# Group 0's q and k rows by on-chip DMAs, its maxima spread over V's pieces

## The diff under test

Units 0 to 3 no longer store group 0's rows to DRAM: from each part, DMAs copy those 32 partitions straight into the stack rows of group 0, as often as the stack holds them (12 DMAs a unit in the place of a reload; all other rows are stored and loaded as before). `rest` has two buffers. DVE does unit 3's third part after `products(4)`, and GpSimd's late third parts count on a semaphore of their own. ScalarE does `upper(1, t)` before `part1(0)`. Four memsets of GpSimd move from ahead of the units to behind them. Maxima begin after the fourth piece of V, and all 42 items are spread over the pieces. The stores of the second and third parts of units 6 and 7 go behind the loads of group 2's stacks.

```diff
+DIRECT_ROWS = [[(0, 48, 80), (16, 64), (32,)], [(0, 16, 32), (48, 64), (80,)]]
+DIRECT_COPIES = 2 * sum(len(rows) for parts in DIRECT_ROWS for rows in parts)
...
+    def copy_part(s, eng, which, tc, part, rows):
+        to = (s.q, s.k)[which][0]
+        for row in DIRECT_ROWS[which][part]:
+            for half in range(2):
+                at = row + half * s.z.HALF
+                eng.dma_start(to[at:at + s.z.HALF, tc].rearrange("p h t -> p (h t)"),
+                              rows[:, half, :]).then_inc(s.s_loaded[0][tc], DMA)
     def loaded(s, eng, g, tc):
-        eng.wait_ge(s.s_loaded[g % RING][tc], DMA * STACK_LOADS * (g // RING + 1))
+        first = DIRECT_COPIES if g % RING == 0 else STACK_LOADS
+        eng.wait_ge(s.s_loaded[g % RING][tc], DMA * (first + STACK_LOADS * (g // RING)))
...
-        rest = wraw[0][:, 0:2 * z.CT].rearrange("p (e t) -> p e t", e=2)
+        rests = [wraw[0][:, 0:2 * z.CT].rearrange("p (e t) -> p e t", e=2), sb("rest_odd", [P, 2, z.CT], F32)]
...
-        EARLY_CUTS = CUTS // 4
-        MAX_CUTS = [(row_max.turn_at[0, 0] - 5) * max(0, n - EARLY_CUTS) // (CUTS - EARLY_CUTS) for n in range(CUTS + 1)]
+        EARLY_CUTS = CUTS // 8
+        MAX_CUTS = [row_max.before * max(0, n - EARLY_CUTS) // (CUTS - EARLY_CUTS) for n in range(CUTS + 1)]
+        DIRECT = NU
+        GROUP_ROWS = P // z.GH
...
+            skip = 1 if n < DIRECT else 0
             for half in range(2):
-                dst = to[g:g + z.GH, part, half].rearrange("g e h t -> g (e h) t")
-                eng.dma_start(dst, parts[n % HOMES][:, part, half, :]).then_inc(s_put[n % HOMES], DMA)
+                dst = to[g + skip:g + z.GH, part, half].rearrange("g e h t -> g (e h) t")
+                eng.dma_start(dst, parts[n % HOMES][skip * GROUP_ROWS:, part, half, :]).then_inc(s_put[n % HOMES], DMA)
...
+            def copy_first_group(n):
+                i, u = UNITS[n]
+                ready = (s_p1, s_p2, s_p3)
+                for part in range(3):
+                    sp.wait_ge(ready[part], n + 1)
+                    if u < z.SG:
+                        sp.wait_ge(s_xn, z.TT)
+                    else:
+                        sp.wait_ge(s_tr, z.KT)
+                    stacks.copy_part(sp, u // z.SG, i, part, parts[n % HOMES][0:GROUP_ROWS, part])
...
-            for n in range(NU - 1):
-                store_parts(n)
-            load_first_stacks(0, 0)
-            store_parts(NU - 1)
-            load_first_stacks(0, 1)
-            store_parts(NU)
+            copy_first_group(0)
+            store_parts(sp, 0)
+            for n in range(1, DIRECT):
+                copy_first_group(n)
+            store_parts(sp, 1)
+            store_parts(sp, 2)
             load_first_stacks(1, 0)
-            store_parts(NU + 1)
+            store_parts(sp, 3)
+            store_parts(sp, 4)
             load_first_stacks(1, 1)
-            for n in range(NU + 2, len(UNITS)):
-                store_parts(n)
+            store_parts(sp, 5)
...                                   # rest_of on GpSimd
-                wait(pool, s_p3, n)
+                part3_done(pool, n - 2)
...                                   # GpSimd ahead of the units
-            for n in range(2):
-                pool.memset(values.group[n][:, :, :, z.HD:], 1.0).then_inc(values.s_ones, 1)
-            pool.wait_ge(values.s_ones, 2)
-            pool.memset(stacks.k[1][z.ROWS:, :, :, :], 1.0).then_inc(stacks.s_ones, 1)
-            pool.wait_ge(stacks.s_ones, 1)
...                                   # and behind them
             pool.wait_ge(s_tr, z.KT)
-            pool.wait_ge(s_p3, len(UNITS))
-            pool.memset(stacks.k[0][z.ROWS:, :, :, :], 1.0).then_inc(stacks.s_ones, 1)
-            pool.wait_ge(stacks.s_ones, 2)
+            part3_done(pool, LAST)
+            for n in range(2):
+                pool.memset(values.group[n][:, :, :, z.HD:], 1.0).then_inc(values.s_ones, 1)
+            pool.wait_ge(values.s_ones, 2)
+            for n in range(2):
+                pool.memset(stacks.k[n][z.ROWS:, :, :, :], 1.0).then_inc(stacks.s_ones, 1)
+                pool.wait_ge(stacks.s_ones, n + 1)
...                                   # part1 on ScalarE
+                if HOMES <= n < HOMES + DIRECT:
+                    stacks.loaded(act, 0, UNITS[n - HOMES][0])
...                                   # ScalarE's order
             for n in range(len(UNITS)):
-                part1(n)
                 if n == 0:
                     for t in range(z.TT):
                         upper(1, t)
+                part1(n)
...
             for n in range(z.KT):
                 store_v(n)
-            row_max.load_rows(act, 0, 0)
+                if n == z.KT - 3:
+                    row_max.load_rows(act, 0, 0)
             row_max.load_rows(act, 0, 1)
...                                   # VectorE, behind products(n)
-                if 2 <= n <= SOON or n > SOON + 2:
+                if 2 <= n <= SOON + 1 or n > SOON + 2:
                     part3(dve, n - 2)
-                if n == SOON:
-
+                if n == SOON + 1:
                     part3(dve, n - 1)
-                    part3(dve, n)
...                                   # SyncE in the attention phase
                 if g == 0:
-                    load_stacks(2, 0)
-                if g + 2 < z.G:
+                    for tc in range(z.NC):
+                        load_stacks(2, tc)
+                        store_parts(sp, 2 * z.NU - z.NC + tc)
+                elif g + 2 < z.G:
                     load_stacks(g + 2, 1)
```

More of the change, by code:

```diff
@@ L460, in layer_kernel @@
         block = keep.enter_context(nc.Block())
-        project_phase(nc, z, c, x, w_in, rope, stacks, row_max, values, block, sem)
+        store_parts = project_phase(nc, z, c, x, w_in, rope, stacks, row_max, values, block, sem)
         stacks.third(sb)
@@ L472, in layer_kernel @@
         singles = [keep.enter_context(nc.psum_tensor(f"bank{n}", [P, z.CT], F32)) for n in range(4, 8)]
-        attention_phase(nc, z, c, x, (w_o, down_t, w_org, up, wq, keys_t), stacks, row_max, values, finish, pairs, singles, block, sem)
+        attention_phase(nc, z, c, x, (w_o, down_t, w_org, up, wq, keys_t), stacks, row_max, values, finish, pairs, singles, block, sem,
+                        store_parts)
         banks = [pair[:, n] for pair in pairs for n in range(2)] + [bank[:, :] for bank in singles]
@@ L533, in project_phase @@
         s_p3 = sem("part3_ready")
+        s_p3_late = sem("late_part3_ready")
         s_put = stacks.s_put
@@ L558, in store_part, with part3_done, store_parts @@
             g = i * z.G + u % z.SG * z.GH
+            skip = 1 if n < DIRECT else 0
             for half in range(2):
-                dst = to[g:g + z.GH, part, half].rearrange("g e h t -> g (e h) t")
-                eng.dma_start(dst, parts[n % HOMES][:, part, half, :]).then_inc(s_put[n % HOMES], DMA)
+                dst = to[g + skip:g + z.GH, part, half].rearrange("g e h t -> g (e h) t")
+                eng.dma_start(dst, parts[n % HOMES][skip * GROUP_ROWS:, part, half, :]).then_inc(s_put[n % HOMES], DMA)
+        def part3_done(eng, n):
+            if n >= POOL_PART3:
+                eng.wait_ge(s_p3_late, n - POOL_PART3 + 1)
+            elif n >= 0:
+                eng.wait_ge(s_p3, n + 1)
+        def store_parts(sp, n):
+            sp.wait_ge(s_p2, n + 1)
+            store_part(sp, n, 1)
+            part3_done(sp, n)
+            store_part(sp, n, 2)
         @block.sync
@@ L575, in load_table @@
                 sp.dma_start(table[:, i], rope[i]).then_inc(s_table[i], DMA)
[L577 to L581, removed]
+            def copy_first_group(n):
[8 more added lines that the diff above has]
+                    stacks.copy_part(sp, u // z.SG, i, part, parts[n % HOMES][0:GROUP_ROWS, part])
             def load_first_stacks(g, tc):
                 sp.wait_ge(s_xn, z.KT)
-                sp.wait_ge(s_tr, z.KT)
                 for n in range(NU // z.SG * tc, NU // z.SG * (tc + 1)):
@@ L617, in part3 @@
             eng.wait_ge(s_p2, n + 1)
-            eng.tensor_tensor(parts[n % HOMES][:, 2], rest[:, :, :], parts[n % HOMES][:, 1], ALU.subtract).then_inc(s_p3, 1)
+            eng.tensor_tensor(parts[n % HOMES][:, 2], rests[n % 2][:, :, :], parts[n % HOMES][:, 1],
+                              ALU.subtract).then_inc(s_p3_late if n >= POOL_PART3 else s_p3, 1)
         def turned(i, t):
@@ L656, in rest_of @@
                         pool.wait_ge(s_wlo[section], z.DC)
-                wait(pool, s_p3, n)
+                part3_done(pool, n - 2)
                 pool.wait_ge(s_p1, n + 1)
-                pool.tensor_tensor(rest[:, :, :], rot[:, n % 2], parts[n % HOMES][:, 0], ALU.subtract).then_inc(s_rest, 1)
+                pool.tensor_tensor(rests[n % 2][:, :, :], rot[:, n % 2], parts[n % HOMES][:, 0], ALU.subtract).then_inc(s_rest, 1)
                 if n >= POOL_PART3:
@@ L711, in part2 @@
```

(5 more changed lines are left out.)

## The computation

```python
x = hidden_states                                    # (2, 1024, 512), float32
q, k, v = (layernorm(x) @ w for w in (wq, wk, wv))   # as 32 heads of 16
q = q * cos + rotate_half(q) * sin                   # the same for k
scores = einsum('bhqd,bhkd->bhqk', q, k) / sqrt(16)  # causal mask
x = x + einsum('bhqk,bhkd->bhqd', softmax(scores), v).reshape(2, 1024, 512) @ wo
x = x + ffn(layernorm(x))
```

## The kernel as it stood

| | before |
|---|---|
| time, median of two runs | 434.95 us |
| profiled execution: time | 434.05 us |
| profiled execution: span of its slowest core, core 2 | 432.3 us |
| spans of the 8 cores | 422.8 to 432.3 us |
| mean granted TensorE clock, core 2 | 0.886 |
| PE busy in the span | 387.8 us (90%) |
| DVE busy | 290.2 us (67%) |
| ACT busy | 211.4 us (49%) |
| POOL busy | 133.9 us (31%) |

### One profiled run, no edit

One profiled execution on the slowest core, in us unless ns is written; L12 is line 12 of the kernel. 1 busy time (PEld: TensorE's weight loads), 2 busy tenths in 40 slices (PEclk: granted clock), 3 DMA queues, 4 the chain that ended last, 5 costly groups with the idle time before them and its releaser, 6 DMA issues.

```text
span 432.3 us, 6294 instructions; the slowest of 8 cores (422.8 to 432.3 us)
## 1 busy us (share of the span) xinstructions
PE 387.8 (90%) x2290; PEld 203.6 (47%) x2290; DVE 290.2 (67%) x541; ACT 211.4 (49%) x338; POOL 133.9 (31%) x142
## 2 busy tenths in 40 slices
PE   0876996999899999999899999999999899879796
PEld 0765874877324333333344343343434233358684
DVE  4675745622696777898798888878978632339842
ACT  1524222222105555566666666966766767420831
POOL 1864556675301102202602112923025240200000
PEclk9986886888755888899999999999999999989959
DMA  7910223233325842123232233134101122700001
GB/s 212 327 43 26 65 94 127 93 106 123 114 90 153 228 127 84 67 48 79 86 96 78 91 99 118 47 86 124 52 5 51 54 97 64 180 4 0 2 1 49
DMA packets 21491, 38.79 MB, mean 90 GB/s; under 512 B 4564, under 2 KB 11220, under 8 KB 21460
## 3 DMA queue, kind: packets, MB, share of 16 engines
q1 hardware_dynamic: 18804, 36.16, 28.2%
q10 hardware_dynamic: 2656, 2.23, 1.7%
HBM read 27.64 MB, written 10.60 MB: 88 GB/s over the span
## 4 chain that ended last, share of the span: by engine, by line
PE 67%; DVE 10%; issue 5%; ACT 4%; DMA 2%; POOL 2%; ACTq 0%; POOLq 0%; DVEq 0%
PE bank L1107 16%; PE bank_pair L1090 14%; PE bank L207 12%; DVE row_max L239 3%; DVE row_max_early_keys L239 3%; PE pu L70 3%; PE bank L214 3%; PE pu L71 3%; PE pu L72 3%; DMA q_stack<-neg_rows 2%; ACT probs L1036 2%; PE bank_pair L70 2%; PE bank_pair L72 2%; PE bank_pair L71 2%; POOL w_in L660 1%
## 5 line engine op out<-in xcount | busy, mean ns | idle before, releaser
L1036 ACT ACTIVATE probs<-bank_pair 128x1024 f32<-128x1024 f32 (+1 forms) x192 | 148.3, 811 | 82.8 <-PE bank_pair L1090 80.8
L239 DVE TENSOR_REDUCE row_max<-bank 128x1 f32<-128x384 f32 (+3 forms) x152 | 92.2, 637 | 26.3 <-PE bank L214 25.2
L998 POOL TENSOR_SCALAR_AFFINE_SELECT probs<-probs 128x512 f32<-128x512 f32 x64 | 41.4, 647 | 191.0 <-ACT probs L1036 191.0
L1090 PE MATMUL bank_pair<-q_stack,k_stack 98*128 98x512 bf16 (+3 forms) x384 | 96.7, 340 | 3.4 <-ACT probs L1036 1.7
L207 PE MATMUL bank<-k_stack,q_stack 96*128 96x512 bf16 (+3 forms) x330 | 94.8, 344 | 0.9 <-DVE row_max_early_keys L239 0.7
L1107 PE MATMUL bank<-probs,v_group 128*32 128x512 f32 (+3 forms) x768 | 84.1, 511 | 3.1 <-ACT out_raw L943 3.1
L239 DVE TENSOR_REDUCE row_max_early_keys<-bank 128x1 f32<-128x512 f32 x112 | 71.6, 685 | 12.0 <-PE bank L207 11.3
L1090 PEld LDWEIGHTS bank_pair<-q_stack,k_stack 98*128 98x128 bf16 x384 | 31.1, 100 | 56.4 <-ACT probs L1036 24.1
L207 PEld LDWEIGHTS bank<-k_stack,q_stack 96*128 96x128 bf16 x330 | 31.1, 100 | 49.8 <-DVE row_max_early_keys L239 15.2
L214 PE MATMUL bank<-causal,ident_b 128*128 128x128 bf16 (+2 forms) x152 | 38.5, 253 | 0.0
L70 PE MATMUL pu<-xhi,whi 128*128 128x512 f32 x60 | 27.6, 460 | 11.7 <-DVE xlo L777 6.5
(11 more groups left out here) (205 smaller groups left out, 503.2 us busy)
## 6 DMA issues: line engine op xcount, KB each, us to landing
out_by_group<-out_raw SPq DMA_DIRECT2D x7, 512.0 KB, 4.1
w_in<-in_w_in SPq DMA_DIRECT2D x12, 256.0 KB, 8.7
q_stack<-q_parts SPq DMA_DIRECT2D x16, 192.0 KB
k_stack<-k_parts SPq DMA_DIRECT2D x16, 192.0 KB
q_stack<-in_x SPq DMA_DIRECT2D x8, 256.0 KB, 7.2
q_stack<-q_parts SPq DMA_DIRECT2D x16, 128.0 KB
k_stack<-k_parts SPq DMA_DIRECT2D x16, 128.0 KB
values<-in_x SPq DMA_DIRECT2D x1, 2048.0 KB, 18.7
```

What stands on the lines that cost most here:

```text
L239: dve.reduce_max(to, bank[:, 0:heads * width].rearrange("p (h k) -> p h k", h=heads), AX.X).then_inc(s.s_taken, 1)
L998: pool.affine_select(out=t, in_=t, compare_op=ALU.is_ge, fill=0.0, base=0, pattern=[[0, z.GH], [1, P]], channel_multiplier=-1).then_inc(s_ ...
L1036: act.activation(probs[step % RING][:, 2 * pair:2 * pair + 2, 0:w], st[pair][:, :, 0:w], ACT.Exp, scale=z.HD ** -0.5).then_inc(s_exp, 1)
L1090: mm = pe.matmul(st[pair][:, h % 2, 0:z.CT - q0(step)], ks[g % RING][0:z.ROWS + MP, kb // z.TT, h, kb % z.TT * P:(kb % z.TT + 1) * P], qs[ ...
```

## Forecast, written ahead of the run

The prediction took VectorE to bound the kernel from V's last piece to attention's start. Its terms, 9 + 3 + 4 + 2 = 18 us, gave 417 us; one microsecond off the gain for overlap made 418 us, range 409 to 429 us.

## Timing with the edit

Change in run time: -1.8%.

The kernel after the change takes 426.74 us (median of 11 runs, 423.31 to 457.8) against 434.35 us (10 runs, 429.88 to 438.38). The ratio is 0.9821, with a 95% interval of 0.9779 to 0.9863. That is 7.6 us; the forecast was 17 us. On two more chips the same pair gave 0.9729 (0.9619 to 0.984) and 0.9809 (0.9759 to 0.9859). The ratios are of fast runs alone and leave out slow ones, such as the one at 457.8 us, in which four cores ran at a mean clock of 0.80.

The account below looks back on a forecast made before the run.

Parts of the forecast that it names:

- are SyncE's work and lie beside the units: Before attention: the 48 small copies cost the units nothing; stacks ready some microseconds before the first maximum needs them.
- strongest way to a slower kernel: Copies queue behind unit 3's late third part, holding back group 0's first maxima, units 5 to 7 and V: about 440 us.
- Maxima among V's pieces, 9 us: V's last piece to attention: VectorE-bound stretch of some 18 us goes, 8 to 9 us of TensorE work moves into V's.
- TensorE's waits for products behind unit 3's third part and for the second chunk's lower half, 4 + 2 us: Before V: new order and second rest buffer cut a 5.3 us wait by about 4, ScalarE's upper half first saves about 2.
- A higher clock in attention's first microseconds, 3 us: Attention's first ten to fifteen microseconds, at clock 0.50 before, run at a higher clock: another 3 us, less sure.
- The later stages unchanged: Later stages of the kernel: claimed unchanged, with no term in the sum.

## Review

### Why the prediction was right in direction and twice too large

The forecast was 418 us, 17 below before; measured were 426.7 and 434.4, a gain of 7.6 us (ratio 0.9821, 0.9779 to 0.9863). The step that failed was that the 48 small copies "are SyncE's work and lie beside the units". They don't. SyncE's queue issues one after the other at about 0.72 us each, and the stores of unit 1, whose buffer unit 6 uses again, stand behind all of them. ScalarE waited 19.8 us for those stores and TensorE stood idle for 17.6 us (75.5 to 93.1 us). With half of the copies issued by ScalarE, TensorE's wait fell from 17.8 to 10.0 us and the time from 426.0 to 416.5. The forecast's own strongest way to a slower kernel named this mechanism, copies that hold back the buffers of units 5 to 7, but priced it as an unlikely end, and not as a term of the sum.

The Trainium skill, in "DMA: Bandwidth & Descriptors", section "Anatomy of one DMA — SWDGE (gpsimd) path", says that DMA engines don't wait on semaphores and that any such wait is on the issuing sequencer before dispatch. The traces agree in what it makes of the order in a queue: the four stores went out at 79.3 us behind the copies, at 59.9 when they stood in front of the copies of units 2 and 3, so their data were ready by then.

Point by point:

- *Maxima among V's pieces, 9 us.* Right up to the first scores: with the maxima alone put back behind V they came 10 us later. At the end of the kernel it was some 5.5 us.
- *TensorE's waits for products behind unit 3's third part and for the second chunk's lower half, 4 + 2 us.* Right mechanism, priced too low. The two waits fell from 5.3 and 6.5 us to 1.6 and 2.0, 8.2 us together, and the projection of q and k ended 14 us earlier, part of it by the clock (0.74 before and 1.00 after, on the slowest cores from 20 to 70 us). On cores with a mean clock of 0.951 it ended at 81.0 us before and 66.9 to 69.5 after; there the two waits had been 7.8 and 7.3 us. The orders did this: without the copies it ended at 67 to 70 too.
- *A higher clock in attention's first microseconds, 3 us.* The clock was 1.00 and not 0.50 from 130 to 140 us. But attention as a whole took as long as before, 244 us on the slowest core, as the changed kernel meets a hole of TensorE from 160 us on (next point).
- *The later stages unchanged.* Wrong, and the change has its second stall there. The stores of units 6 and 7 went ahead of the six weights' loads, which began at 143 to 147 us instead of 136 to 140, while group 0's output store comes 2 us earlier on cores at the higher clock. The loads of 2.8 MB then met the small loads of row maxima and that store: it landed after 14.7 to 17.3 us, and TensorE was busy for 17.6 to 21.2 of the 25 us from 160 on such cores. With the weights' loads alone moved behind that store, it landed after 4.7 to 6.0 us, TensorE was busy for 22.5 to 23.7, and the time was 421.6 us. But the hole is not the change's alone. The slowest core of the kernel before doesn't show it (busy for 24.6 of 25 us, the store landed after 3.5): its clock was at 0.82, and its store went out at 175 us instead of 162. Two cores of the kernel before at 0.951 and 0.943 were busy for 21.8 and 22.4, with the store landing after 13.5 and 11.5. From first to last score these two took 239 us, the changed kernel 241 to 245 and with the weights moved 236 or 237. So the change made attention 2 to 6 us longer at that clock, and moving the weights gave some 3 us more than the change had lost. The kernel before with the weights moved was not run.

**The main cause.** At the higher clock the change gains nothing: what it saves, the stall of TensorE behind SyncE's queue takes back almost whole, and the larger hole in attention the rest. Cores whose mean granted clock is 0.925 or more have median spans of 415.4 to 417.3 us before (four sets of 10 to 119 cores, on three chips) and 417.1 to 417.7 us after (three sets of 26 to 78). Eight runs of the kernel before in which no core was low had a median time of 425.0 us, and ten such runs of the kernel after, on other chips, 426.4 us. Two cores at 0.951 show where it goes:

| us | before | after |
|---|---|---|
| start to the last matmul of q and k | 81.0 | 68.9 |
| from there to the first scores | 44.0 | 55.5 |
| first to last score | 238.9 | 241.0 |
| span | 414.1 | 415.7 |

The measured 7.6 us come from cores at the lower clock, those with a mean under 0.92 and 0.81 granted in long stretches. Before, they make up 44 of 56 core spans on one chip and 56 of 72 on another, at a median of 428 us, and the slowest core of each of these 16 runs is one of them. After, they are 6 of 32 and 6 of 40, at 419 us, and in eight of nine runs the slowest core is one at the higher clock. So the lower clock cost 11 us before and 2 after. Part of that is schedule: on such cores the first scores came at 128.5 to 131.5 us before and 125.8 to 127.5 after. Part of it is that slower matmuls now fall into the idle. On a core at 0.90 of the kernel after, TensorE's wait was 14.5 us instead of 17.4, it was busy for 23.7 of the 25 us from 160 instead of 19.4, and from first to last score it took no longer than one at 0.95. With the weights moved, and the hole gone, the lower clock cost 7 us again (419.2 against 412.2), and with both stalls gone 9.5 (409.6 against 400.1, only two low cores). The last part is the clock itself: six of the 14 low cores in two profiles before stay at 0.82 until 240 us and take 249 to 250 us from first to last score, and the four profiled after are back at 1.00 from 185 us on.

With both stalls taken away, by unit 1's and 2's stores in front and the weights later, the time was 409.3 us against 426.0, and the spans at the higher clock 400 us against 415 to 417 before the change: 16.8 us less, some 11 of them ahead of the first scores. That is about the gain that was forecast, and it shows what the queue's order had cost; it holds some 3 us by which attention is now shorter than in the kernel before. The forecast had all of its gain as schedule at one clock; at the higher clock none of it came.

Why fewer cores fall to the lower clock, and for a shorter time, was not settled. On one chip, where the kernel before took 426.8 us, only 32 of its 152 core spans were low, and the experiments there had about as few. The idle of 17.6 us isn't the reason, since with both stalls gone 38 of 40 spans had a mean clock of 0.96 or more. The granted 0.81 of stretches is what the Trainium skill, in "TensorE: Matmul & The Clock Gate", section "Seeing it yourself", calls a limit on peak current, 13/16 of full speed, that takes a whole die while several of its cores run dense matmuls. The level agrees with the traces; that it takes the whole die doesn't. In a profile of the kernel before, cores 4 and 5 had 0.897 and 0.898 beside 0.951 and 0.943 on cores 6 and 7 of the same die.

### What to carry to other kernels

Add a queue's issue times up as one engine's work, and ask which later buffer is freed by a store that stands behind the new entries: 48 copies held the queue for 41 us and made a stall of 18 us. When a stage is pulled forward, look at what bulk transfer its small, urgent DMAs now meet. On eight cores compare spans at an equal granted clock before a difference in time is called schedule, and at each level of the clock: where a slower clock costs nothing, as here from 160 to 185 us, TensorE waits for something else, and the cost comes back once that wait is gone.

### What the runs showed of the hardware

- An on-chip copy of 32 rows of 1 KB (32 KB) took 0.67 us to issue on SyncE's queue (median of 48), against 0.42 for a load into a stack of q from DRAM that carries 64 to 192 KB.
- A store of a part took 0.5 us to issue in the best case and up to 9.4 us in the worst (with group 0 through DRAM again), so that four of them held the queue for 13.75 us.
- The granted clock went down to 0.81 in pairs of cores (0 and 1, 2 and 3, and so on): in each of the runs on the last two chips both cores of a pair were low or neither. A core at a mean of 0.89 took 11 us more than one at 0.95 in the kernel before, and one at 0.90 took 2 us more in the kernel after.
- TensorE was back at 1.00 from 185 to 240 us, while it was busy for 52.2 of these 55 us, on the slowest core of the kernel before, and at 0.82 in the same stretch on another core of that profile.
